# A packed input table, eight exponential slots, a last pair in three expert steps, and new engine orders in an audio tower kernel

## The chip, the cores and the metric

The kernel runs on all 8 cores of one Trainium2 chip. Each core takes 8 of the 64 batch elements, in four pairs, and no core needs another. The metric is the device time of the slowest core in microseconds (us). A core's engines are TensorE (PE, matrix products), VectorE (DVE), ScalarE (ACT), GpSimd (POOL) and SyncE (SP), which only issues DMAs here; ScalarE issues a few as well. Each engine works through its own list of instructions in order and waits for semaphores that others raise.

## The reference

x has 64 batch elements of 256 rows of 64 channels. Cut to what matters:

```python
# 1. windows of 9 rows: 248 tokens for each batch element
key, qry = x_win @ W_key, x_ctr @ W_qry
score = tanh(qry + key + b) @ v                # 9 scores for each token
h = sum(x_win * softmax(score))
# 2. attention, 8 heads of 64 channels over the 248 tokens
z = layernorm(h)
A = softmax((z @ WQ) @ (z @ WK).T / sqrt(8))
h = h + (A @ (z @ WV)) @ Wout + bout
# 3. mixture of 8 experts, the best 2 of each token
z = layernorm(h)
p = softmax of the two best of (z @ Wg.T + bg)
h = h + sum over e of p[e] * (relu(z @ W1[e].T + b1[e]) @ W2[e].T + b2[e])
```

## The kernel before, in words

A core works on four pairs p = 0 to 3 of two batch elements. Every step of a pair is a small function of TensorE that fills one or two of the eight PSUM banks, and one of VectorE or ScalarE that drains them. `PE_ORDER` names each TensorE step with its pair and first bank; `free(step, p)` waits until the last users of those banks are drained. The orders of all engines are written out by hand, as lists of calls at the end of each engine's function; these lists set the order of everything here.

The steps of a pair are:

- **Windows.** `keys_queries` (L1106) makes keys and queries from the transposed input xt; ScalarE copies them out (L507). `query_plus_key` (L298) adds them for nine window places: VectorE does it for pairs 0 and 1 (pair 0 in three parts), GpSimd's `sums(p)` for pairs 2 and 3, nine lines each. ScalarE takes the tanh (L519), `window_scores` (L1040) the products with v, `window_rows`, `softmax_shift`, `window_exp`, `softmax_norm` (L762 among others), `window_weights`, `window_spread` and `band_weights` the softmax, `window_sum` (L1017) the weighted sum.
- **First norm.** `h_rows`, `squares1`, `variance1`, GpSimd's `root(p, 0)` (L363), `norm1`, `norm1_cols`.
- **Attention.** `gram` (two), `row_max` (eight, L968, reduced by VectorE at L736), `maxima` (two: TensorE flips four row maxima, ScalarE copies them with a minus sign at L525, SyncE writes them into a row of g by DMA), `score` (eight, L940), `scores_exp` (ScalarE, L412, into one of `PROBS` slots of prob), `attend_sum` (four, L1004), `attn_sums` (ScalarE, L420, into ut), `denominators` (a DMA of a row of ut), `invert` (VectorE, L688 and L691), `inverses` (two, L1127), `normalise` (L700), `project` (L1028), `residual`.
- **Experts.** `h2_centred`, `h2_rows`, `norm2_cols` with `squares2`, `variance2`, `root(p, 1)`, `norm2`; `gate` (L980), `gate_scores`, `gate_ranks`, `gate_exp`, `gate_weights` on VectorE and ScalarE; `layer1` (eight, L929) with `relu` (L396); `layer2` (four, L992, two experts each) with `expert_out` (L405, into yt); `expert_rows` (two, L904: 16 flips of 64 columns) and VectorE's `weigh` (L711). `expert_sum` folds the weighted rows: GpSimd's for pairs 0 to 2 (L369 to L374), VectorE's for pair 3 (L719 to L724). `store` writes a pair out.

Weights are prepared at the start: `set_up_maps` (L882, from a load called maps, 384 KB) and `set_up_products`. `keep_warm(n, k)` makes k products whose result nobody reads. SyncE's first twelve DMAs and ScalarE's first three bring in everything, each engine's in the order of issue: on SyncE the transposed input of pair 0 (128 KB), tmap and ident (128 KB), maps, the other constants, the transposed inputs of pairs 2 and 3, the inputs, Wout and the expert weights; on ScalarE kq_w (128 KB), tok and the transposed input of pair 1 (128 KB).

## Time and profile before

| | |
|---|---|
| time, median of 3 runs | 196.16 us (195.16 to 196.51) |
| profiled execution | 195.6 us, span 193.8 us |
| spans of the cores | 192.0 to 193.8 us |
| TensorE busy | 177.0 us (91%) |
| VectorE busy | 116.8 us (60%) |
| ScalarE busy | 115.8 us (60%) |
| GpSimd busy | 38.1 us (20%) |
| chain that ended last, by engine | PE 79%, DVE 4%, POOL 4%, DMA 4%, ACT 3% |
| DMA moved | 4.57 MB, nearly all in the first 17 us |

The span runs from the first to the last instruction of the slowest core; the time of an execution is some 2 us longer. Busy time of TensorE is modelled, since its products overlap: a busy share near 100% says that there was always one in flight, and the step from one product to the next says how dense they are. A float32 product of 496 columns stands in the trace as two instructions.

### The profile page before, as it was taken

To read this page: it belongs to the slowest core of one execution; us is meant where nothing else is said; L and a number is where in the kernel's file an instruction comes from. 1 tells how busy PE (TensorE), PEld (TensorE's weight loads), DVE (VectorE), ACT (ScalarE), POOL (GpSimd) and SP (SyncE) were. 2 spreads that over 40 slices of the span, in tenths; PEclk is the share of its full clock that TensorE was granted. 3 is DMA by queue.
4 is the path that set the end of the run, shared out by engine and by line. 5 is a ranking of instruction groups with operands and counts; after the bars stand their busy time and mean duration, and the time that the engine had idled before them with its cause. 6 is when DMAs were issued, how large, how long until landed. Compare 5 with 4: busy or idle time off the path is not lost.

```text
span 193.8 us, 3729 instructions; the slowest of 8 cores (192.0 to 193.8 us)
## 1 busy us (share of the span) xinstructions
PE 177.0 (91%) x1544; PEld 87.5 (45%) x1544; DVE 116.8 (60%) x189; ACT 115.8 (60%) x167; POOL 38.1 (20%) x54
## 2 busy tenths in 40 slices
PE   5398788889999999999999999999999999999950
PEld 2285664353434454553444444443454454364320
DVE  5564748985648987517796583024166848449183
ACT  3158647566859662878873528558591288568510
POOL 3006526600020002100000000206132019309200
PEclk9999999999999999999999999999999999999995
DMA  5992000000000000000000000000001000000000
GB/s 98 258 319 91 3 0 5 0 5 2 2 2 7 2 0 3 2 3 3 2 0 0 8 2 0 0 3 0 3 0 31 2 0 3 26 0 5 26 0 26
DMA packets 3353, 4.57 MB, mean 24 GB/s; under 512 B 1048, under 2 KB 2568, under 8 KB 3336
## 3 DMA queue, kind: packets, MB, share of 16 engines
q1 hardware_dynamic: 2904, 4.07, 7.4%
q10 hardware_dynamic: 432, 0.26, 0.5%
q8 instruction: 12, 0.20, 0.4%
q14 instruction: 5, 0.04, 0.1%
HBM read 3.69 MB, written 0.51 MB: 22 GB/s over the span
## 4 chain that ended last, share of the span: by engine, by line
PE 79%; DVE 4%; POOL 4%; DMA 4%; ACT 3%; issue 3%; ACTq 0%; DVEq 0%; POOLq 0%
PE psum L940 14%; PE psum L1004 14%; PE psum L992 13%; PE psum L929 13%; PE psum L904 4%; DMA xt<-in_xT 4%; PE psum L1028 4%; PE psum L968 3%; POOL tanh L298 3%; ACT tanh L519 2%; PE psum L1127 2%; PE psum L1106 2%; PE psum L952 2%; PE psum L1080 2%; PE psum L882 1%
## 5 line engine op out<-in xcount | busy, mean ns | idle before, releaser
L736 DVE TENSOR_REDUCE mx<-psum 128x4 f32<-128x992 f32 x32 | 36.8, 1185 | 9.1 <-PE psum L968 9.0
L412 ACT ACTIVATE prob<-psum 124x992 f32<-124x992 f32 x32 | 30.9, 997 | 8.2 <-PE psum L940 5.9
L396 ACT ACTIVATE hid<-psum 128x992 f32<-128x992 f32 x32 | 30.5, 997 | 3.8 <-PE psum L929 3.5
L940 PE MATMUL psum<-g,nst 64*124 64x496 f32 x128 | 30.6, 588 | 0.1
L929 PE MATMUL psum<-n2st,w1g 64*128 64x496 f32 x128 | 30.4, 590 | 0.0
L363 POOL TENSOR_TENSOR stat<-stat,power 124x4 f32<-124x4 f32 x8 | 8.1, 1012 | 111.6 <-DVE stat L670 111.6
L1004 PE MATMUL psum<-prob,nn 124*64 124x496 f32 x128 | 28.8, 584 | 0.0
L992 PE MATMUL psum<-hid,w 128*64 128x496 f32 x128 | 28.6, 583 | 0.0
L405 ACT ACTIVATE yt<-psum,biases 128x496 f32<-128x496 f32 x16 | 10.7, 675 | 19.5 <-PE psum L992 19.5
L711 DVE TENSOR_TENSOR yw<-psum,comb 124x1024 f32<-124x1024 f32 x8 | 9.7, 1223 | 13.6 <-PE psum L904 13.6
L420 ACT ACTIVATE ut<-psum 128x496 f32<-128x496 f32 x16 | 9.1, 580 | 12.2 <-PE psum L1004 12.2
L929 PEld LDWEIGHTS psum<-n2st,w1g 64*128 64x128 f32 x128 | 11.1, 187 | 9.4 <-issue 6.2
L992 PEld LDWEIGHTS psum<-hid,w 128*64 128x64 f32 x128 | 8.8, 136 | 13.8 <-issue 12.4
L940 PEld LDWEIGHTS psum<-g,nst 64*124 64x124 f32 x128 | 11.0, 183 | 8.7 <-issue 5.2
L1004 PEld LDWEIGHTS psum<-prob,nn 124*64 124x64 f32 x128 | 8.4, 136 | 14.0 <-issue 13.0
L298 POOL TENSOR_TENSOR tanh<-kq 128x261 f32<-128x261 f32 x18 | 11.0, 647 | 14.3 <-PE psum L1040 14.3
L968 PE MATMUL psum<-nst,g 64*128 64x248 bf16 x128 | 12.0, 271 | 1.1 <-DVE mx L736 0.5
L700 DVE TENSOR_TENSOR utn<-psum,ut 128x992 f32<-128x992 f32 x8 | 9.3, 1189 | 5.0 <-PE psum L1127 4.9
L968 PEld LDWEIGHTS psum<-nst,g 64*128 64x128 bf16 x128 | 5.3, 95 | 12.7 <-issue 6.7
L369 POOL TENSOR_TENSOR yw<-yw 124x512 f32<-124x512 f32 x6 | 8.0, 1329 | 15.3 <-DVE yw L711 15.2
L519 ACT ACTIVATE tanh<-tanh,tok 128x756 f32<-128x756 f32 (+1 forms) x6 | 9.2, 1554 | 1.2 <-POOL tanh L298 1.2
L1106 PE MATMUL psum<-xt,kq_w 128*128 128x256 f32 x16 | 7.0, 583 | 3.0 <-DMA xt<-in_xT 3.0
(115 smaller groups left out, 211.9 us busy)
## 6 DMA issues: line engine op xcount, KB each, us to landing
w1g<-in_experts SPq DMA_DIRECT2D x1, 516.0 KB, 6.7
hid<-in_last SPq DMA_DIRECT2D x1, 516.0 KB, 8.0
w<-in_W2T SPq DMA_DIRECT2D x1, 512.0 KB, 7.6
out<-xt SPq DMA_DIRECT2D x4, 124.0 KB
prob<-in_maps SPq DMA_DIRECT2D x1, 384.0 KB, 6.9
xin<-in_x SPq DMA_DIRECT2D x1, 384.0 KB, 8.3
const<-in_const SPq DMA_DIRECT2D x1, 268.0 KB, 7.1
xt<-in_xT SPq DMA_DIRECT2D x1, 256.0 KB, 8.5
```

Source lines behind the costliest of these rows:

```text
L298: return engine.tensor_tensor(steps_of(to, [SKEWED + 1, n], [WIN, SPAN], [1, WIN]), steps_of(query, [1, n], [WIN, SPAN], [1, WIN]), steps_ ...
L396: nc.scalar.activation(hid[:, e, :, :], banks_of(f"l1_{e}", p)[:, :, 0:PAIR], ACT.Relu).then_inc(drained[f"l1_{e}"], 1)
L405: nc.scalar.activation(yt[:, ep, :], bank_of(f"l2_{ep}", p)[:, 0:PAIR], ACT.Identity, bias=b2[:, ep:ep + 1]).then_inc(drained[f"l2_{ep}"], 1)
L412: nc.scalar.activation(prob[0:HALF, prob_slot(p, i), :].rearrange("p (k n) -> p k n", k=2), banks_of(f"s{i}", p)[0:HALF, :, 0:PAIR], ACT.E ...
L519: nc.scalar.activation(of, of, ACT.Tanh, bias=tok[:, 1:2]).then_inc(tanh_done, 1)
L736: V.tensor_reduce(to[:, :, :, b], banks_of(f"mx{i}", p)[:, :, 0:PAIR].rearrange("p r (k s) -> p r k s", k=2), AX.X, ALU.max).then_inc(drai ...
L929: last = mm(banks_of(f"l1_{e}", p)[:, c, 0:PAIR], w1[rows, e, :], tokens(n2st[rows, p % 2]), start=True, stop=True)
L940: last = mm(banks_of(f"s{i}", p)[0:HALF, par, 0:PAIR], nst[rows, p % 2, b, tt, 0:HALF], g[rows, p % 2, four, :, b * TOKENS:(b + 1) * TOKEN ...
L968: last = mm(banks_of(f"mx{i}", p)[:, par, TOKENS * k:TOKENS * k + TOKENS], hi_half(g[rows, p % 2, four, k, at:at + 128]), keys, start=True ...
L992: last = mm(bank_of(f"l2_{ep}", p)[64 * par:64 * par + 64, 0:PAIR], w2[:, 2 * e + c, :], hid[:, e, c, :], start=(c == 0), stop=(c == 1))
L1004: last = mm(bank_of(f"av{i}", p)[64 * par:64 * par + 64, 0:PAIR], nn[0:HALF, p % 2, 2 * b + tt, 0:C], prob[0:HALF, prob_slot(p, 2 * i + tt ...
L1106: last = mm(bank_of("kq", p)[:, LENGTH * k:LENGTH * k + LENGTH], kq_w[:, k, :], xt[:, p, :], start=True, stop=True)
```

## The change

- **One table.** kq_w, tok, the transposed inputs xt0 to xt3, the constants and the inputs x0 to x3 are packed side by side into one tensor of 128 rows, and one tile `table`. Five ranges of its columns are loaded: load 0 (kq_w, xt0, tok; 258 KB) first on SyncE, then maps, load 2 (xt2, xt3; 256 KB), load 3 (constants and x0; 396 KB), Wout, load 4 (x1 to x3; 384 KB) and the expert weights; load 1 (xt1, tmap, ident; 256 KB) is ScalarE's only DMA. Each has a semaphore. SyncE issues ten loads instead of twelve.
- **Eight slots** for exponentials instead of six: the eight of a pair each have one of their own.
- **The last pair's expert rows** are made, weighed and summed in three steps (experts 0 to 3, then 4 and 5, then 6 and 7) instead of two of four experts.
- **New orders** of all engines and new banks; the second `keep_warm` has 9 products instead of 4.

```diff
-PROBS = 6
+PROBS = 8
...
+TABLE, LOADS = {}, [0]
+for _group in ((("kq_w", 4 * C), ("xt0", LENGTH), ("tok", 4)),
+               (("xt1", LENGTH), ("tmap", 2 * C), ("ident", 128)),
+               (("xt2", LENGTH), ("xt3", LENGTH)),
+               (("centre", C), ("spread", 256), ("band", 128), ("lower", 64), ("rankmax", 8), ("pick", 16),
+                ("x0", 4 * C)),
+               (("x1", 4 * C), ("x2", 4 * C), ("x3", 4 * C))):
...
+KEYS_LOAD, ROWS_LOAD, CONSTS_LOAD, X_LOAD = (0, 1, 2, 2), 1, 3, (3, 4, 4, 4)
...
+        def experts_of(p, pp):
+
+            return ((0, 1), (2,), (3,))[pp] if p == LAST else (2 * pp, 2 * pp + 1)
...
+        def load(eng, n):
+
+            cols = slice(LOADS[n], LOADS[n + 1])
+            eng.dma_start(table[:, cols], io["table"][:, cols]).then_inc(table_loaded[n], 16)
...
-            sp.dma_start(xt[:, 0, :], xt_v[:, 0, :]).then_inc(xt_loaded[0], 16)
-            sp.dma_start(const[:, 0:CONST_FIRST], io["const"][:, 0:CONST_FIRST]).then_inc(tmap_loaded, 16)
+            load(sp, 0)
             sp.dma_start(maps_in, io["maps"]).then_inc(maps_loaded, 16)
-            sp.dma_start(const[:, CONST_FIRST:], io["const"][:, CONST_FIRST:]).then_inc(const_loaded, 16)
-            sp.dma_start(xt[:, 2:PAIRS, :], xt_v[:, 2:PAIRS, :]).then_inc(xt_loaded[2], 16)
-            sp.dma_start(xin[:, 0], io["x"][:, 0]).then_inc(x_loaded[0], 16)
+            load(sp, 2)
+            load(sp, 3)
             sp.dma_start(wo_in, io["Wout"].rearrange("(h p) c -> p h c", p=128)).then_inc(wo_loaded, 16)
-            sp.dma_start(xin[:, 1:], io["x"][:, 1:]).then_inc(x_loaded[1], 16)
+            load(sp, 4)
...
-            sums(2); root(0, 0); root(1, 0); sums(3); root(2, 0); root(0, 1); root(3, 0); root(1, 1); root(2, 1)
...
+            sums(2); sums(3); root(0, 0); root(1, 0); root(2, 0); root(0, 1); root(3, 0); root(1, 1)
...
-            act.dma_start(kq_w[:, :, :].rearrange("p k u -> p (k u)"), io["W_kq"]).then_inc(kq_loaded, 16)
-            act.dma_start(tok[:, :], io["tok"]).then_inc(tok_loaded, 16)
-            act.dma_start(xt[:, 1, :], xt_v[:, 1, :]).then_inc(xt_loaded[1], 16)
+            load(act, 1)
...
-            keys_queries(0); keys_queries(1); window_tanh(0, 0); set_up_maps(); window_tanh(0, 1); window_tanh(0, 2)
-            keys_queries(2); score_rows(0); window_tanh(1); window_exp(0); score_rows(1); window_weights(0)
...
+            keys_queries(0); window_tanh(0, 0); keys_queries(1); window_tanh(0, 1); window_tanh(0, 2)
+            keys_queries(2); score_rows(0); set_up_maps(); window_tanh(1); window_exp(0); keys_queries(3)
...
+                V.tensor_tensor(yw[:, pp % 2, :, 0:n].rearrange("p par ep q c -> p par (ep q) c"),
+                                banks_of("yn", 2 * p + pp)[0:HALF, :, 0:4 * n * C].rearrange("p par (m c) -> p par m c", c=C),
+                                comb[:, p % 2, :, eps[0]:eps[0] + n, :].rearrange("p par ep (q o) -> p par (ep q) o", o=1)
+                                .broadcast_to([HALF, 2, 4 * n, C]), ALU.mult).then_inc(drained["yn"], 1)
...
+                n = len(experts_of(p, pp))
+                link(V.tensor_tensor(yw[:, pp % 2, 0, 0:n], yw[:, pp % 2, 0, 0:n], yw[:, pp % 2, 1, 0:n], ALU.add))
+                if n == 2:
+                    link(V.tensor_tensor(yw[:, pp, 0, 0], yw[:, pp, 0, 0], yw[:, pp, 0, 1], ALU.add))
...
-            keys_queries(3); window_rows(0); keep_warm(1, 4); window_scores(1); window_weights(0); window_rows(1)
+            keys_queries(3); window_rows(0); keep_warm(1, 9); window_scores(1); window_weights(0); window_rows(1)
...
-            weigh(0, 0); variance2(2); norm2(2); gate_scores(1); weigh(0, 1); invert(3); normalise(3, 0)
...
+            residual(2); variance2(2); norm2(2); invert(3); weigh(0, 1); normalise(3, 0); normalise(3, 1)
...
-            layer1(3, 4); layer1(3, 6); layer2(3, 0); layer2(3, 1); layer2(3, 2); expert_rows(3, 0); layer2(3, 3)
-            expert_rows(3, 1)
+            layer2(2, 3); layer2(3, 0); expert_rows(2, 1); layer1(3, 6); expert_rows(3, 0); layer2(3, 2)
+            layer2(3, 3); expert_rows(3, 1); expert_rows(3, 2)
```

The orders are told by the built programs better than by these lists. ScalarE at its start, before (L507 copies keys and queries, L519 is the tanh, L532 the maps' copy, L428 the score rows, L447 the softmax's exponential):

```order
L507 ACTIVATE kq<-psum 128x2x256 x2
L519 ACTIVATE tanh<-tanh,tok 128x3x252
L532 ACTIVATE utn<-psum 128x512
L519 ACTIVATE tanh<-tanh,tok 128x3x252 x2
L507 ACTIVATE kq<-psum 128x2x256
L428 ACTIVATE sc<-psum 128x63
L519 ACTIVATE tanh<-tanh,tok 128x9x252
L447 ACTIVATE sexp<-sexp 63x72
```

and with the change (the same in this order are L514, L526, L539, L435 and L454):

```order
L514 ACTIVATE kq<-psum 128x2x256
L526 ACTIVATE tanh<-tanh,table 128x3x252
L514 ACTIVATE kq<-psum 128x2x256
L526 ACTIVATE tanh<-tanh,table 128x3x252 x2
L514 ACTIVATE kq<-psum 128x2x256
L435 ACTIVATE sc<-psum 128x63
L539 ACTIVATE utn<-psum 128x512
L526 ACTIVATE tanh<-tanh,table 128x9x252
L454 ACTIVATE sexp<-sexp 63x72
```

The second copy of keys and queries has moved behind the first tanh, and the maps' copy from between the parts of pair 0's tanh to just ahead of pair 1's.

GpSimd after its first memsets, before (L298 is a line of `sums`, L363 a `root`, L369 and L370 begin an `expert_sum`):

```order
L352 MEMSET rden 128x248
L298 ISA
L298 TENSOR_TENSOR tanh<-kq 128x261 x9
L363 TENSOR_TENSOR stat<-stat,power 124x4 x2
L298 TENSOR_TENSOR tanh<-kq 128x261 x9
L363 TENSOR_TENSOR stat<-stat,power 124x4 x5
L369 TENSOR_TENSOR yw<-yw 124x512
L370 TENSOR_TENSOR yw<-yw 124x256
```

and with the change (L307, L370, L376, L377):

```order
L359 MEMSET rden 128x248
L307 ISA
L307 TENSOR_TENSOR tanh<-kq 128x261 x18
L370 TENSOR_TENSOR stat<-stat,power 124x4 x6
L376 TENSOR_TENSOR yw<-yw 124x512
L377 TENSOR_TENSOR yw<-yw 124x256
```

The sums of pair 3 have moved ahead of the first two roots.

VectorE at its end, from the last `weigh` of pair 3's experts 0 to 3, before (L711 weighs, L719 and L720 fold, L724 adds to the result):

```order
L711 TENSOR_TENSOR yw<-psum,comb 124x1024
L719 TENSOR_TENSOR yw<-yw 124x512
L720 TENSOR_TENSOR yw<-yw 124x256
L724 TENSOR_TENSOR xt<-h,yw 124x256
L711 TENSOR_TENSOR yw<-psum,comb 124x1024
L719 TENSOR_TENSOR yw<-yw 124x512
L720 TENSOR_TENSOR yw<-yw 124x256
L724 TENSOR_TENSOR xt<-xt,yw 124x256
```

and with the change (L718, L727, L729, L733):

```order
L718 TENSOR_TENSOR yw<-psum,comb 124x1024
L727 TENSOR_TENSOR yw<-yw 124x512
L729 TENSOR_TENSOR yw<-yw 124x256
L733 TENSOR_TENSOR table<-h,yw 124x256
L718 TENSOR_TENSOR yw<-psum,comb 124x2x256
L727 TENSOR_TENSOR yw<-yw 124x256
L733 TENSOR_TENSOR table<-table,yw 124x256
L718 TENSOR_TENSOR yw<-psum,comb 124x2x256
L727 TENSOR_TENSOR yw<-yw 124x256
L733 TENSOR_TENSOR table<-table,yw 124x256
```

The second weigh of 1024 elements with its two folds has become two of 512 elements with one fold of 256 each, so there are two more instructions.

## Rows read from the trace of the kernel before

**Rows 1.** Windows (from:to, us; engines' busy us and count; granted clock; DMA share; GB/s).
```profile
60.00:80.00 20.00, 20.00 (x174) 10.04 (x172) 16.09 (x17) 12.68 (x21) 1.01 (x1) 1.00 0.01 3
```

**Rows 2.** Chain of waits, whole span (start us, duration us, what).
```profile
27.01 1.02 POOL stat L363
...
31.81 5.48 POOL tanh L298 x9
37.32 2.19 ACT tanh L519
...
41.69 2.76 PE psum L940 x12
...
53.03 5.14 PE psum L1004 x24
```

**Rows 3.** Timeline at the tail (start, duration us, engine, line, op, tiles; idle before).
```profile
186.08 0.67 ACT L405 ACTIVATE yt<-psum,biases 128x496 f32<-128x496 f32 x1 [1.71 <-PE psum L992]
...
186.90 0.69 PE L904 MATMUL psum<-const,yt 64*124 64x64 f32 x16 [0.87 <-ACT yt L405]
187.72 1.23 DVE L711 TENSOR_TENSOR yw<-psum,comb 124x1024 f32<-124x1024 f32 x1 [0.50 <-PE psum L904]
188.98 0.69 DVE L719 TENSOR_TENSOR yw<-yw 124x512 f32<-124x512 f32 x1
189.71 0.42 DVE L720 TENSOR_TENSOR yw<-yw 124x256 f32<-124x256 f32 x1
190.17 0.43 DVE L724 TENSOR_TENSOR xt<-xt,yw 124x256 f32<-124x256 f32 x1
```

**Rows 4.** Timeline of core 1, TensorE, 12 to 15 us.
```profile
12.96 1.33 PE L1040 MATMUL psum<-tanh,vplace 128*32 128x63 f32 x72
```

**Rows 5.** Timeline of core 6, the first 17 us.
```profile
1.66 0.43 SPq L306 DMA_DIRECT2D prob<-in_maps  x1
...
3.83 2.02 PE L1106 MATMUL psum<-xt,kq_w 128*128 128x256 f32 x4
...
5.95 0.60 ACT L507 ACTIVATE kq<-psum 128x512 f32<-128x512 f32 x1 [1.91 <-PE psum L1106]
6.58 2.75 DVE L298 TENSOR_TENSOR tanh<-kq 128x783 f32<-128x783 f32 x3 [1.86 <-ACT kq L507]
...
10.67 2.77 PE L882 MATMUL psum<-const,prob 128*128 128x128 f32 x12
...
11.41 0.92 ACT L519 ACTIVATE tanh<-tanh,tok 128x756 f32<-128x756 f32 x1
...
14.92 1.37 PE L1040 MATMUL psum<-tanh,vplace 128*32 128x63 f32 x72
...
16.24 1.13 PE L1106 MATMUL psum<-xt,kq_w 128*128 128x256 f32 x4
```

**Rows 6.** Spans and granted clocks of the cores.
```profile
core 1: 192.0 us, clock 0.978
...
core 6: 193.8 us, clock 0.987
```

**Rows 7.** The page, part 2: GB/s in 40 slices of 4.84 us.
```profile
GB/s 98 258 319 91 3 0 5 0 5 2 2 2 7 2 0 3 2 3 3 2 0 0 8 2 0 0 3 0 3 0 31 2 0 3 26 0 5 26 0 26
```

**Rows 8.** The page, part 6: DMA issues (KB each, us to landing).
```profile
prob<-in_maps SPq DMA_DIRECT2D x1, 384.0 KB, 6.9
```

**Rows 9.** Timeline, 30 to 48 us.
```profile
37.82 0.39 PE L904 MATMUL psum<-const,mx 128*32 128x128 f32 x2
```

**Rows 10.** Instructions of the tile sn (ns min/median/max).
```profile
L762 DVE TENSOR_TENSOR sn<-sn x8: 226/228/574, 19.6 to 55.2; 63x72 f32<-63x72 f32 x8
```

**Rows 11.** Timeline, 136 to 152 us.
```profile
137.72 0.58 ACT L420 ACTIVATE ut<-psum 128x496 f32<-128x496 f32 x1 [0.99 <-PE psum L1004]
...
143.54 1.68 DVE L688 RECIPROCAL rden<-den 16x248 f32<-16x248 f32 x1
...
147.12 0.64 PE L1127 MATMUL psum<-rden,pick 128*64 128x248 bf16 x8 [0.28 <-DVE rden L691]
```

More of the change, by code:

```diff
@@ L582, in _ @@
+            relu(3, 0); expert_out(2, 0); relu(3, 1); relu(3, 5); relu(3, 4); gate_exp(3); expert_out(2, 3)
+            expert_out(3, 1); expert_out(3, 0); relu(3, 7); relu(3, 6); expert_out(3, 2); expert_out(3, 3)
         @block.vector
@@ new lines, in _ @@
+            layer1(0, 5); row_max(3, 5); score(2, 1); row_max(3, 6); score(2, 3); row_max(3, 7); score(2, 5)
+            row_max(3, 4); score(2, 7); attend_sum(2, 1); inverses(1, 1); inverses(1, 0); layer2(0, 2)
+            attend_sum(2, 3); project(1); attend_sum(2, 0); maxima(3, 1); maxima(3, 0); h2_centred(1)
+            attend_sum(2, 2); layer2(0, 3); layer2(0, 1); h2_rows(1); score(3, 7); norm2_cols(1); score(3, 5)
+            score(3, 1); score(3, 4); gate(1); expert_rows(0, 0); layer1(1, 5); score(3, 0); score(3, 2)
@@ L1266 @@
     arrays = {
-        "W_kq": keys_queries,
-        "tok": lay(np.tile(np.stack([np.asarray(L0_tok_v), np.asarray(L0_tok_b)], 1), (2, 1))),
         "maps": lay(np.concatenate([
```

252 lines of the change are left out of this document (122 added, 130 removed), and 59 rows, old and new, of the table PE_ORDER.

## The prediction

> **What bounds the kernel now.** I read three things in order: where TensorE is dense, what happens before that, and what happens after its last product. From 60 to 80 us TensorE is busy 20.00 of 20 us at a granted clock of 1.00 [rows 1]. Busy spans are modelled, so I check the rate: in the chain of waits 24 products of 496 columns take 5.14 us, 0.214 us each [rows 2], which is one column a cycle of 2.4 GHz (0.207 us), and nothing stands between them. The chain runs on such stretches from the first score at 41.69 us [rows 2] to the last second-layer product, which ends at about 186.0 us [rows 3]. Those 144.3 us are work that the change does not touch: it makes the same products in another order. Only three things can move the time: the start, the tail, and new holes in the dense part.
>
> That the start passes through to the end can be read between cores. Core 1 begins the first window scores (L1040, pair 0) at 12.96 us [rows 4], core 6 at 14.92 us [rows 5]: 1.96 us apart. Their spans are 192.0 and 193.8 us [rows 6], 1.8 us apart. Of a microsecond at the start, nine tenths are found again at the end.
>
> **The start, on core 6.** Call E the end of pair 0's window scores, 14.92 + 1.37 = 16.3 us [rows 5]. In the kernel before, ScalarE has keys_queries(1) ahead of the first tanh; that copy needs the second transposed input, so the first tanh starts at 11.41 us although VectorE began its sums at 6.58 us [rows 5]. Now the order is copy, tanh, copy, tanh, tanh, and the second input is in load 1, the first of the other queue. Steps:
> - Load 0 (258 KB) and load 1 (256 KB) must share the engines where 384 KB stood before (three 128 KB loads). The second slice of the page moved 258 GB/s [rows 7]: 130 KB more are 0.5 us. Bounds: 0 if longer rows move better, 2.3 us at the rate of the maps load (384 KB in 6.9 us [rows 8]). I take 0.4, by the slice, and start keys_queries(0) at 4.2 us, not 3.83.
> - Its result is copied 2.12 us after its start (5.95 - 3.83), VectorE starts 0.63 us later and needs 0.9 us a third (2.75/3) [rows 5]: first tanh at 7.9 us, with a short step between. Three tanh of 0.92 us and the copy of 0.60 us [rows 5] end at 7.9 + 3.4 = 11.3 us; the last third of the scores takes 0.5 us more: E can't be below 11.8 us.
> - TensorE has keys_queries(1), the maps, keys_queries(2), then the scores. The maps load was issued at 1.66 us and took 6.9 us [rows 5, 8]: 8.6 us. It keeps its place behind the same bytes (642 KB of its queue, 256 KB of the other, to 640 and 257 KB before), so I leave it there. Before, TensorE only reached it at 10.67 us. Then maps 2.6 us and keys_queries(2) 1.7 us if they go at the pace of the rows at 3.83 and 10.67 us (1.2 GHz, whatever the granted clock says), half of that at the pace of the row at 16.24 us, where the same four products take 1.13 and not 2.02 us [rows 5]. Slow: 8.6 + 2.6 + 1.7 + 1.4 = 14.3 us. Fast: the maps are no limit and E is 11.8 us.
> - So E lies between 11.8 and 14.3 us. TensorE has almost no hole from its first product to the maps now, where it stood between the end of keys_queries(0), 5.85 us, and the second input's landing; but the slowest of eight cores counts. I take 12.9, a little under the middle: **3.4 us gained**.
>
> After E three terms of my own reading:
> - ScalarE now has set_up_maps between score_rows(0) and tanh(1). That copy has the shape of the keys-queries copy, 0.60 us [rows 5], and its queue holds tanh(1), window_exp(0) and the whole softmax of pair 0. Five more warming products before scores(1), 0.2 us each, end 0.5 us after tanh(1) but still before window_weights(0), which waits longer for the softmax: hidden by it. Together **0.75 us lost**; bounds 0.2 and 1.2.
> - GpSimd now does sums(3) before root(0). Two sums of 5.5 us each [rows 2] from E on end at E + 11.2; root(0) began at 27.01 = E + 10.7 [rows 2], and is itself 0.75 us later now, E + 11.4. So the root is not held up, by 0.2 us. What it buys: tanh(3) (2.19 us, from 37.32 [rows 2]) stood before the copy of the first row maxima, which were flipped by 38.2 us [rows 9], but copied at 39.5; the first score came 2.2 us after that copy (DMA of the maxima) at 41.69 [rows 2]. Without tanh(3) there, 1.3 us. VectorE must then deliver the next four maxima earlier too and has no slack left for it, so I take half: **0.7 us gained**, bounds 0 and 1.3.
> - GpSimd's sums(3) now run while VectorE does the softmax of pair 1. The tensor op L762 takes 0.228 us alone and 0.574 us beside GpSimd [rows 10]: two of them, 0.7 us, all but 0.1 us behind set_up_products on TensorE. At nothing; without that cover 0.7 us. The Trainium skill (SBUF — State Buffer, Who interferes with whom) says that a VectorE instruction with two SBUF inputs and a GpSimd one that reads SBUF lock each other out for a whole instruction. The trace agrees (0.574 to 0.228); by the full lock, for one line of GpSimd's sums (5.5 us for nine, 0.6 us) at a bad moment, the sum would be 0.6 us higher.
>
> Start in sum: 3.4 - 0.75 + 0.7 = 3.35 us.
>
> **The dense part.** I followed what each engine has queued ahead of a TensorE step. Eight exponential slots instead of six only take waits away from ScalarE, and its idle time is no bound here: nothing. The one place where distance shrinks much is pair 3's denominators. Before, the last ut copy began at 137.72 us and the inverses at 147.12, 9.4 us later [rows 11], while TensorE had 36 products of 0.208 us and 1.2 us of flips to do, 8.7 us: it stood 0.7. Now three layer1 and two layer2 (28 products, 5.8 us) and 1.3 us of flips lie between, 7.1 us. The chain itself changes: its ut copy ended at 138.3, and a small DMA with its wait took 2.2 us for the maxima (39.5 to 41.69 [rows 2]), so the denominators were there by 140.5; the reciprocal began at 143.54 [rows 11], since weigh(0,1) stood ahead of it: 3.0 us. Now invert(3) comes first, and instead the ut copy waits about 1.0 us behind h2_rows(2) and its flips. 9.4 - 3.0 + 1.0 = 7.4 us against 7.1, then weigh(0,1) stands between invert(3) and the normalisation: 1.2 us more for project(3), of which layer2(1,1) and (1,2) cover nearly all. 0.3 to 1.0 us, against 0.7 before. For this and its like I take **0.3 us lost**; bounds 0 and 2.4 (no wait saved on VectorE). Also, relu(3,3) now heads ScalarE's queue until layer2(2,1) is made, with expert_out(2,2) behind it; TensorE has layer1(3,2) and (3,0) to do meanwhile, so nothing.
>
> **The tail.** Let T be the end of the last second-layer product, 186.0 us. Before: copy 0.7, flips 0.7, weigh 1.23, fold 0.69, fold 0.42, add 0.43 [rows 3]: last add ends at 190.6 = T + 4.6. Now the last pair's experts 4-5 and 6-7 come apart. VectorE is free at about T + 0.5 (weigh(3,0) and its sums end there); the rows of step 1 are ready at T + 0.4. Weigh of half the size: 0.69 us (a 512-element fold; half of 1.23 is the lower bound 0.62), add 0.42, add 0.43, with links 1.6 us: T + 2.1. The rows of step 2 are ready at T + 1.3, so VectorE, not TensorE, sets the end: again 1.6 us, T + 3.7. **0.9 us gained**; bounds 0.4 (one more semaphore round for each added link) and 1.3. The store after it stays.
>
> **Sum.** The profiled execution took 195.6 us (span 193.8). 195.6 - 3.35 - 0.9 + 0.3 = 191.65; its median of runs is 0.56 us above (196.16): **192.2 us**.
>
> **The rivals.**
> 1. *Slow pace through the start.* TensorE stays at the half pace of rows 3.83 and 10.67 until E on the slowest core, as core 6 does before, whose maps go at 1.2 GHz and end at 13.4 us [rows 5]. E is 14.3: 1.4 us given back, 193.6 us. For: one late core of eight is enough. Against: TensorE has lost its hole. The Trainium skill (TensorE: Matmul & The Clock Gate, What's actually happening) says the clock has two levels, rises after sustained work and that the point varies from run to run, and between cores 1 and 6 the start does differ [rows 4, 5]; by that rule this is the time. Chance 0.20.
> 2. *Holes in the dense part.* The new orders leave less distance somewhere; the denominators of pair 3 stall 2.4 us, or as much in sum over several places. 194.5 us. For: VectorE and ScalarE are in order, and one late step holds all behind it. Against: my reading of distances. Chance 0.20.
> 3. *Slower: the maps load.* It stands second in its queue, and TensorE's third step now reaches it first. If load 0's and load 1's longer rows or the denser start push its landing from 8.6 us, E is landing + 5.7. The gains of start and tail are eaten at E = 17.1, a landing at 11.4 us; at 12.5 us the kernel takes 197.3. Against: same bytes ahead of it, 6.9 us before. Chance 0.05.
> 4. *More than forecast:* E near 11.8 on all cores and the full 1.3 us at the first score: 190.5 us. Chance 0.10.
>
> The forecast itself has 0.45, and its own range is 191.3 to 193.1.
>
> **Numbers.** The range of 8 in 10 goes from rival 4 to rival 2: 190.3 to 194.9. About 1% is what can be told from no change: 194.2 and 198.1 us. Below 194.2 are the forecast, rival 4, nearly all of rival 1 and the better half of rival 2: 0.83. Within: the rest of 2 and half of 3, 0.14. Slower 0.03.
>
> **What would show it.** Right: the first tanh at 8 us and pair 0's scores over by 13 us on core after core; set_up_maps' copy just before tanh(1); the first score at about 38.5 us; TensorE dense from there; last add about 3.7 us after the last second-layer product, VectorE without a pause in it. Wrong: keys_queries(0) later than 5 us; maps waited for beyond 9 us; root(0) held by sums(3); stalls of over 1 us before inverses(3,0) or in the row maxima of pair 1.

## The result, and the profile after

| | median of runs (us) | profiled execution (us) | its slowest core (span, us) | spans of the cores (us) |
|---|---|---|---|---|
| before (the runs beside it) | 195.94 | 195.6 | core 6, 193.8 | 192.0 to 193.8 |
| after | 193.12 | 193.67 | core 1, 191.9 | 188.3 to 191.9 |

The ratio is 0.986, 95% interval 0.983 to 0.990: the change makes the kernel 1.4% faster, 2.7 us by the ratio. 192.2 us was forecast, with a range of 190.3 to 194.9, so the sum lay 0.9 us low. Its terms lay further off, in both directions.

The start of the slowest core after, as its timeline has it (start, duration, engine, line, operation, tiles; idle time before it and what ended it). L1116 is `keys_queries`, L891 `set_up_maps`, L1050 `window_scores`, L526 `window_tanh`.

```profile
6.87 3.78 PE L1116 MATMUL psum<-table 128*128 128x256 f32 x8 [2.83 <-DMA table<-in_table]
...
9.04 0.60 ACT L514 ACTIVATE kq<-psum 128x512 f32<-128x512 f32 x1 [5.00 <-PE psum L1116]
...
10.44 2.72 PE L891 MATMUL psum<-table,prob 128*128 128x128 f32 x12
10.68 0.93 ACT L526 ACTIVATE tanh<-tanh,table 128x756 f32<-128x756 f32 x1 [1.04 <-DVE tanh L307]
...
13.00 1.03 PE L1116 MATMUL psum<-table 128*128 128x256 f32 x4
13.96 1.20 PE L1050 MATMUL psum<-tanh,vplace 128*32 128x63 f32 x72
```

The first row begins at 6.87 us where the row of before that answers to it began at 3.83 [rows 5], and the wait in front of it is for load 0. The order of ScalarE is as meant (copy, tanh, copy, tanh, tanh), but it starts 3.1 us late. The second input, though, came no later than the first: both `keys_queries` are one unbroken piece of 3.78 us. E is 13.96 + 1.20 = 15.16 us, against 16.29.

The page's part 6 says how long load 0 was under way (KB, us from issue to landing):

```profile
table<-in_table SPq DMA_DIRECT2D x1, 258.0 KB, 6.1
...
prob<-in_maps SPq DMA_DIRECT2D x1, 384.0 KB, 6.5
```

Over the eight cores that first row begins at 5.00, 6.87, 4.46, 6.09, 6.27, 4.86, 6.36 and 4.96 us, and the spans follow it (188.8, 191.9, 188.3, 190.1, 190.1, 189.5, 190.9 and 188.9 us).

Behind E, the chain of waits (start, duration, what) up to the first gram product (L961), and from there to the first score product (L949):

```profile
17.64 0.42 DVE utn L652
18.06 0.43 DVE utn L652
18.52 0.23 DVE ssum L762
...
20.92 0.43 PE psum L1066 x4
...
30.25 1.12 PE psum L961 x4
...
34.19 2.08 ACT tanh L526
...
40.52 2.55 PE psum L949 x12
```

The chain counts a step only from the end of the step ahead of it, and ends of products are modelled. The start of a product is not, so the marks below are taken from timelines. These matter here: `window_weights(0)` and the first gram product before, and after the exponential of pair 0 (L454) and the first score:

```profile
20.84 0.42 PE L1056 MATMUL psum<-const,sn 63*96 63x63 f32 x4 [0.64 <-DVE sn L762]
```

```profile
30.05 1.94 PE L952 MATMUL psum<-nst,a_w 64*128 64x496 f32 x8 [0.35 <-ACT nst L461]
```

```profile
17.91 0.25 ACT L454 ACTIVATE sexp<-sexp 63x72 f32<-63x72 f32 x1
...
40.36 2.72 PE L949 MATMUL psum<-g,nst 64*124 64x496 f32 x12
```

`window_weights(0)` (L1066) comes 5.76 us after E where it was 4.55 us before. VectorE's copies of the maps, which the change put behind softmax_shift(0) (L652 are the last two), lie on the chain and end at 18.50 us. ScalarE's copy holds up tanh(1) and with it the exponential of pair 0, which ends at 18.16 us, so VectorE's are the later of the two. The first gram product is 1.33 us later behind E than before (15.09 against 13.76 us). The last leg, from the first gram product to the first score, has no GpSimd sums in it any more: its tanh(3) starts at 34.19 us and not at 37.32 [rows 2], and the leg takes 10.11 instead of 11.64 us. The two nearly cancel: the first score is 25.2 us behind E, and 25.4 before (41.69 - 16.29).

The tail, as VectorE's timeline has it (L846 to L849 are `gate_weights`, L718 `weigh`, L727 and L729 its folds, L733 the last add):

```profile
179.60 1.23 DVE L718 TENSOR_TENSOR yw<-psum,comb 124x1024 f32<-124x1024 f32 x1 [4.16 <-PE psum L913]
180.74 0.18 DVE L846 TENSOR_TENSOR rank<-rank,gexp 124x32 f32<-124x32 f32 x1
...
181.39 0.91 DVE L849 TENSOR_TENSOR comb<-rank,gmax 124x32 f32<-124x32 f32 x1
182.34 1.23 DVE L718 TENSOR_TENSOR yw<-psum,comb 124x1024 f32<-124x1024 f32 x1
...
185.35 0.69 DVE L718 TENSOR_TENSOR yw<-psum,comb 124x512 f32<-124x512 f32 x1
...
186.99 0.69 DVE L718 TENSOR_TENSOR yw<-psum,comb 124x512 f32<-124x512 f32 x1
...
188.17 0.43 DVE L733 TENSOR_TENSOR table<-table,yw 124x256 f32<-124x256 f32 x1
```

VectorE has no pause from 179.60 us to the end. The last second-layer product ends at T = 184.3 us; the last add at 188.60, T + 4.3, against T + 4.6 [rows 3]. VectorE stood idle for 4.16 us before `weigh(2, 1)`, and then did `gate_weights(3)` (1.6 us), which could have gone into that pause.

### The profile page after: what moved, and what is told of

Its sections match the earlier page's. It is cut to its first block, busy times and chain, and to the rows that moved or that the text cites. A ratio compares the mean times of both kernels' runs of the same rounds, so it can differ in the third digit from the quotient of the medians.

```text
span 191.9 us, 3733 instructions; the slowest of 8 cores (188.3 to 191.9 us)
## 1 busy us (share of the span) xinstructions
PE 176.5 (92%) x1549; PEld 87.8 (46%) x1549; DVE 116.9 (61%) x191; ACT 115.7 (60%) x167; POOL 37.8 (20%) x54
## 4 chain that ended last, share of the span: by engine, by line
PE 83%; DVE 8%; DMA 3%; ACT 3%; issue 1%; ACTq 0%; DVEq 0%
PE psum L949 14%; PE psum L1013 14%; PE psum L938 14%; PE psum L1001 12%; PE psum L977 4%; PE psum L1038 4%; PE psum L913 4%; DMA table<-in_table 3%; PE psum L1116 3%; PE psum L961 2%; PE psum L1137 2%; PE psum L1090 2%; PE psum L1050 2%; DVE yw L718 1%; PE psum L891 1%
## 5 line engine op out<-in xcount | busy, mean ns | idle before, releaser
L745 DVE TENSOR_REDUCE mx<-psum 128x4 f32<-128x992 f32 x32 | 36.9, 1185 | 12.5 <-PE psum L977 12.1
L949 PE MATMUL psum<-g,nst 64*124 64x496 f32 x128 | 31.7, 590 | 0.0
L370 POOL TENSOR_TENSOR stat<-stat,power 124x4 f32<-124x4 f32 x8 | 8.2, 1026 | 102.2 <-DVE stat L675 102.2
L1001 PEld LDWEIGHTS psum<-hid,w 128*64 128x64 f32 x128 | 8.6, 136 | 14.2 <-issue 13.3
L949 PEld LDWEIGHTS psum<-g,nst 64*124 64x124 f32 x128 | 10.6, 182 | 7.0 <-issue 4.2
L376 POOL TENSOR_TENSOR yw<-yw 124x512 f32<-124x512 f32 x6 | 7.9, 1314 | 29.2 <-DVE yw L718 29.2
L718 DVE TENSOR_TENSOR yw<-psum,comb 124x1024 f32<-124x1024 f32 (+1 forms) x9 | 9.9, 1105 | 6.0 <-PE psum L913 5.9
L307 POOL TENSOR_TENSOR tanh<-kq 128x261 f32<-128x261 f32 x18 | 11.0, 653 | 13.1 <-PE psum L1050 13.1
L977 PEld LDWEIGHTS psum<-nst,g 64*128 64x128 bf16 x128 | 5.6, 95 | 13.7 <-issue 7.7
L526 ACT ACTIVATE tanh<-tanh,table 128x756 f32<-128x756 f32 (+1 forms) x6 | 9.2, 1554 | 1.0 <-DVE tanh L307 1.0
L1116 PE MATMUL psum<-table 128*128 128x256 f32 x16 | 5.9, 523 | 2.8 <-DMA table<-in_table 2.8
```

The source lines that it names most:

```text
L307: return engine.tensor_tensor(steps_of(to, [SKEWED + 1, n], [WIN, SPAN], [1, WIN]), steps_of(query, [1, n], [WIN, SPAN], [1, WIN]), steps_ ...
L718: V.tensor_tensor(yw[:, pp % 2, :, 0:n].rearrange("p par ep q c -> p par (ep q) c"), banks_of("yn", 2 * p + pp)[0:HALF, :, 0:4 * n * C].re ...
L745: V.tensor_reduce(to[:, :, :, b], banks_of(f"mx{i}", p)[:, :, 0:PAIR].rearrange("p r (k s) -> p r k s", k=2), AX.X, ALU.max).then_inc(drai ...
L949: last = mm(banks_of(f"s{i}", p)[0:HALF, par, 0:PAIR], nst[rows, p % 2, b, tt, 0:HALF], g[rows, p % 2, four, :, b * TOKENS:(b + 1) * TOKEN ...
L977: last = mm(banks_of(f"mx{i}", p)[:, par, TOKENS * k:TOKENS * k + TOKENS], hi_half(g[rows, p % 2, four, k, at:at + 128]), keys, start=True ...
L1001: last = mm(bank_of(f"l2_{ep}", p)[64 * par:64 * par + 64, 0:PAIR], w2[:, 2 * e + c, :], hid[:, e, c, :], start=(c == 0), stop=(c == 1))
```

## The experiments

Three marks are read from the timeline of each trace, on its slowest core: E, the start S of the first score product, and the end of the last add. The table gathers them; the texts below take the kernels one by one. Each ratio is to the kernel before, run beside it. (In its chain the changed kernel's S is 40.52 us, which gives the 1.37 us of an expectation below; in its timeline it is 40.36.)

| kernel | ratio (95%) | E | S | S - E | last add | last add - S |
|---|---|---|---|---|---|---|
| before | 1 | 16.29 | 41.69 | 25.4 | 190.60 | 148.9 |
| s6_table: table alone | 0.994 (0.992 to 0.996) | 15.35 | 40.73 | 25.4 | 189.64 | 148.9 |
| s10_orders: orders alone | 0.995 (0.993 to 0.997) | 15.92 | 41.18 | 25.3 | 189.46 | 148.3 |
| after | 0.986 (0.983 to 0.990) | 15.16 | 40.36 | 25.2 | 188.60 | 148.2 |
| s11_table_one: table, one queue | 0.980 (0.978 to 0.981) | 12.76 | 38.17 | 25.4 | 187.07 | 148.9 |
| s2_onequeue: after, one queue | 0.972 (0.969 to 0.975) | 11.62 | 36.88 | 25.3 | 185.09 | 148.2 |
| best3: with four edits | 0.967 (0.965 to 0.970) | 11.58 | 36.45 | 24.9 | 184.20 | 147.8 |

**s2_onequeue: load 1 leaves the other queue.** Why is load 0 late?

```diff
             load(sp, 0)
+            load(sp, 1)
             sp.dma_start(maps_in, io["maps"]).then_inc(maps_loaded, 16)
...
-            load(act, 1)
```

> The changed kernel with load 1 issued by SyncE behind load 0 instead of by ScalarE beside it; load 0 stays whole (258 KB). Theory A in the form that all bytes in flight beside load 0 delay it: load 0 has the DMA engines for itself, keys_queries(0) starts at 4.0 to 4.5 us, ratio about 0.98. Rival B (the size of load 0 itself, or its rows, make it late whatever runs beside it): keys_queries(0) still between 4.5 and 6.9 us, and keys_queries(1) not sooner, ratio 0.986 or worse.

190.26 us, ratio 0.972: another 2.9 us, the largest step of this study. The list of its DMA issues (KB, us to landing), and the start of its slowest core, in two fences:

```profile
table<-in_table SPq DMA_DIRECT2D x1, 258.0 KB, 3.1
```

```profile
3.94 2.86 PE L1116 MATMUL psum<-table 128*128 128x256 f32 x8
...
7.42 1.60 PE L891 MATMUL psum<-table,prob 128*128 128x128 f32 x12 [0.63 <-DMA prob<-in_maps]
...
10.42 1.20 PE L1050 MATMUL psum<-tanh,vplace 128*32 128x63 f32 x72
```

The same 258 KB take 3.1 us and not 6.1, all eight cores begin between 3.83 and 4.15 us, and their spans lie within 0.8 us of each other (187.5 to 188.3). The first row again holds both inputs' products: load 1, now issued behind load 0, was hardly late for its own use. That is Theory A, and the time fell by more than it had said (0.972, not 0.98). So what ran beside the first load delayed it, on the slowest core by 3 us. In the changed kernel the packets of the two queues alternate, and the maps' packets, of the first queue, run from 4.0 us while load 0's last ones still run at 6.0. The edit takes both load 1 and the maps from load 0's side, and no run parts the two. The Trainium skill (DMA: Bandwidth & Descriptors, Issuing engines are not separate DMA queues) says that transfers started by different engines run on the same 16 DMA engines and interleave, so that starting them in parallel saves only the issuing time. The trace agrees that they interleave, and here the saved issue (about 0.4 us) went with a first landing 3 us later.

**s1_split: the first load cut in two.** Is it instead the length of load 0?

```diff
-for _group in ((("kq_w", 4 * C), ("xt0", LENGTH), ("tok", 4)),
+for _group in ((("kq_w", 4 * C), ("tok", 4)), (("xt0", LENGTH),),
```

(its first part on ScalarE's queue ahead of load 1, the second on SyncE's)

> The changed kernel with its first load cut in two: kq_w and tok (130 KB) go first on ScalarE's queue, xt0 (128 KB) first on SyncE's; load 1 follows on ScalarE's. Nothing else moves. Theory A (the bytes that must be in before the first product set the start: 258 KB on one queue with 256 KB beside it landed at 6.8 us on core 1 of the changed kernel, 128 KB each at 3.8 to 4.3 in the kernel before): keys_queries(0) starts at 4.0 to 4.5 us on every core, pair 0's scores end 2 us sooner on the slowest core, and since nine tenths of that pass on, the time falls by 1.5 to 2 us to about 191.3, a ratio to before near 0.976. Rival B (the landing is late for another reason, such as the wide rows of the table, and the cut changes nothing): keys_queries(0) between 4.5 and 6.9 us, ratio 0.986. Rival C (the landing is not the limit, since the maps load and the pace of TensorE stand next): first product early, but scores end no sooner, ratio 0.986.

193.91 us, ratio 0.989 (0.986 to 0.992): no better than the changed kernel. Its core 5, the slowest:

```profile
4.17 2.05 PE L1117 MATMUL psum<-table 128*128 128x256 f32 x4
...
7.98 2.07 PE L1117 MATMUL psum<-table 128*128 128x256 f32 x4 [1.76 <-DMA table<-in_table]
9.85 2.77 PE L892 MATMUL psum<-table,prob 128*128 128x128 f32 x12
12.41 1.87 PE L1117 MATMUL psum<-table 128*128 128x256 f32 x4
```

`keys_queries(0)` is early, at 3.85 to 4.69 us on the eight cores, as Theory A had it, but the 191.3 us of that theory did not follow: load 1 (6.8 us from issue to landing by the page) now holds `keys_queries(1)`. It only changed which of the loads on two queues was late. The maps and `keys_queries(2)` behind it then took 2.77 and 1.87 us, where they took 2.72 and 1.03 in the changed kernel, so that E is no earlier (15.41 us).

**s6_table and s10_orders: the two halves of the change alone.** The first has the table, its loads and the eight slots with all the orders and the two tail steps of before; the second has the new orders, slots and steps with the loads cut and queued as before:

```diff
-            load(sp, 0)
+            load(sp, 2)
+            load(sp, 4)
...
-            load(act, 1)
+            load(act, 0)
+            load(act, 1)
+            load(act, 3)
```

(here 0 is `kq_w`, 1 `tok`, 2 and 3 the first two inputs, 4 the maps' columns with `ident`)

> The packed table with its five ranges, both queues and eight slots, but every order of the engines as before the change and two steps for the last pair. Theory (load 0 lands later beside load 1, the orders alone gave what was gained): keys_queries(0) starts at 4.5 to 6.9 us and not 3.8 to 4.3 us, E (the end of pair 0's window scores) is no earlier than before on the slowest core, 15.5 to 17 us, since ScalarE still waits for keys_queries(1) ahead of the first tanh; first score 11.6 us behind the first gram as before. Ratio 0.997 to 1.012. Rival (the packing itself gave the gain): ratio 0.986 to 0.990 and E near 15.

> The orders, the eight slots and the three steps of the changed kernel, but with nine loads cut, ordered and put on the two queues as before the change. Theory (only the table moves E, the orders give 0.6 us in the dense part and 0.2 us in the tail): keys_queries(1) still waits for the second input's landing at 8.0 to 9.0 us, the maps and keys_queries(2) follow it on TensorE, and E on the slowest core is 15.9 to 16.4 us as before, however early the first tanh is; first score E + 25.2 to 25.5; ratio 0.994 to 0.997. Rival (the new order of ScalarE's start is what gained): E by 15.2 us or less on the slowest core, ratio 0.986 to 0.990.

The table alone gave more than I allowed (0.994, where 0.997 to 1.012 stood): I had looked at load 0 alone. In the kernel before it was `keys_queries(1)` that waited, to 8.0 to 9.0 us, and in the packed form both inputs are there by 6.7 us on the slowest core. The second input is what the next steps need, so a first load that is 3 us late still makes E 0.9 us earlier (15.35). The orders alone came out at 0.995, as the theory had it: on the slowest core the first tanh is already at 8.36 us and helps little (E 15.92 against 16.29 us), since TensorE waits for the second input and the maps and `keys_queries(2)` follow.

```profile
8.36 0.93 ACT L526 ACTIVATE tanh<-tanh,table 128x756 f32<-128x756 f32 x1 [1.04 <-DVE tanh L305]
8.86 2.08 PE L1118 MATMUL psum<-table 128*128 128x256 f32 x4 [2.24 <-DMA table<-in_table]
...
14.71 1.21 PE L1052 MATMUL psum<-tanh,vplace 128*32 128x63 f32 x72
```

What the orders give besides lies behind S: 148.2 to 148.3 us from the first score to the last add, and 148.9 without them, in every pair of kernels of the table and on all eight cores of each. Half of it is the dense part and half the tail, 0.3 us each in s10_orders, where the theory had 0.6 and 0.2. Together the halves make 0.989 multiplied out, and 0.986 was measured; the intervals (0.983 to 0.990) don't tell the two apart.

**s11_table_one: the table on one queue with the old orders.** Are the orders worth something at the start once the loads are early?

> The packed table on SyncE's queue alone (load 1 behind load 0), with every order of the engines, the maps' place and the two tail steps as before the change. Theory (with early loads the order copy, tanh, copy, tanh, tanh of ScalarE is worth something): keys_queries(0) starts at 3.8 to 4.3 us, but the first tanh waits for keys_queries(1)'s copy, 8.2 to 8.6 us, E is 12.2 to 12.9 us against 11.3 with the new orders; ratio 0.979 to 0.984, against 0.972 of the new orders with this queue. Rival (the orders are worth nothing at the start): E near 11.4 us, ratio 0.974 to 0.978.

0.980 and E = 12.76 us, as the theory had it, though its first tanh is even earlier than I wrote, 7.69 us: E is 1.1 us later than in s2_onequeue with the new orders (11.62). On two queues the same step is 0.2 us (15.35 to 15.16). But each of these pairs compares two single cores, whose loads and pace differ. Counted from each core's first product, and as the median of the eight cores, E comes 8.1 us later with the old orders and 7.5 with the new ones on two queues, and 8.2 and 7.5 on one queue. So the new orders are worth 0.6 to 0.7 us of the start with either queueing of the table. The ratios agree: 0.994 to 0.986 on two queues and 0.980 to 0.972 on one are 1.5 us each, of which 0.8 to 0.9 us lie behind E. With the old loads (s10_orders) they are worth 1.0 us, of which 0.8 lie behind E, so some 0.2 us of the start.

**s5_pool: GpSimd's sums(3) put back.** What brought the last leg before S?

```diff
-            sums(2); sums(3); root(0, 0); root(1, 0); root(2, 0); root(0, 1); root(3, 0); root(1, 1)
+            sums(2); root(0, 0); root(1, 0); sums(3); root(2, 0); root(0, 1); root(3, 0); root(1, 1)
```

> The changed kernel with one step moved: GpSimd does sums(3) behind root(1,0) again, as before the change; tanh(3) keeps its new place on ScalarE. Theory: what brought the first score 1.37 us nearer to the first gram product is that tanh(3) no longer waits for sums(3) ahead of the copy of the first row maxima. Then the sums end near 36 us again, tanh(3) (2.2 us) and what stands behind it end later, and the first score comes 1.3 to 2.5 us later than 40.4 us while the first gram stays at 30.2: ratio to the kernel before 0.993 to 0.998, against 0.986 of the changed kernel. Rival: the other orders of VectorE (row maxima) brought it, and the first score comes within 0.4 us of 40.4: ratio 0.984 to 0.989.

199.37 us, ratio 1.018 (1.015 to 1.020): 6.2 us slower than the changed kernel by the ratios, over twice what I allowed. Its chain:

```profile
31.85 5.48 POOL tanh L307 x9
37.36 2.19 ACT tanh L526
39.55 0.89 ACT g L506
...
42.15 2.05 PE psum L1050 x72
...
46.19 2.56 PE psum L949 x12
```

sums(3) ends at 37.3 us as it did before [rows 2], but the orders of ScalarE and TensorE now have `gram_out(1, 0)` and the whole of pair 3's window scores behind tanh(3) and ahead of the first score, so S is at 46.0 us. Part of it is the clock. The windows of the same core (columns: from:to, us; busy us and count of PE, PEld, DVE, ACT and POOL; granted clock; DMA share; GB/s):

```profile
38.00:40.00 2.00, 0.00 (x0) 0.00 (x0) 0.00 (x0) 2.00 (x2) 0.00 (x0) 0.84 0.00 0
...
42.00:44.00 2.00, 2.00 (x74) 1.88 (x72) 1.41 (x2) 0.90 (x2) 0.00 (x0) 0.50 0.01 4
```

TensorE stood idle for 4.14 us, from 36.35 to 40.49 us; within that time the granted clock fell to 0.50 (1.2 GHz), and it stayed there until 46 us: the window scores (L1050) take 2.05 us where the changed kernel's at 38.25 us took 1.13. So the theory's direction holds (with the new orders sums(3) has to come early) and its size doesn't; that one step alone brought the shorter last leg can't be read from it, because undone alone it leaves a mix of orders that is worse than either.

**s4_maps: the maps' copies earlier.**

```diff
-            keys_queries(2); score_rows(0); set_up_maps(); window_tanh(1); window_exp(0); keys_queries(3)
+            keys_queries(2); set_up_maps(); score_rows(0); window_tanh(1); window_exp(0); keys_queries(3)
...
-            ...; sums(1); softmax_shift(0); set_up_maps()
+            ...; sums(1); set_up_maps(); softmax_shift(0)
```

> The changed kernel with the maps' copies moved forward: on ScalarE set_up_maps ahead of score_rows(0), where it idles 0.6 us, on VectorE ahead of softmax_shift(0), where it idles 1.4 us. Theory: the two places of the maps' copies cost 0.8 us between pair 0's scores and window_weights(0) (5.8 us in the changed kernel, 4.6 before), 0.45 on ScalarE and 0.35 on VectorE; the time falls by 0.7 us, ratio about 0.9825. Rival: VectorE's longer softmax instructions beside GpSimd's sums make the difference and the copies are hidden; ratio 0.986.

192.67 us, ratio 0.983 (0.981 to 0.986), 0.3% under the changed kernel's; the two intervals overlap. The ratio is the one that the theory named, but not by its mechanism. The softmax of pair 0 was done at 19.3 us on the slowest core (E = 13.82), but TensorE was not free for it:

```profile
16.64 2.06 PE L881 MATMUL psum<-rden 128*128 128x496 bf16 x9 [1.65 <-DVE sexp L755]
18.62 1.20 PE L1050 MATMUL psum<-tanh,vplace 128*32 128x63 f32 x72
19.76 0.42 PE L1066 MATMUL psum<-table,sn 63*96 63x63 f32 x4
```

The softmax is only 0.2 us nearer to E than in the changed kernel (E + 5.5, not + 5.7). VectorE's sums(1) end at 14.4 us here, after E, so copies ahead of softmax_shift(0) are in its way too; in the kernel before they ended at 14.2 us, 2.1 us ahead of E. Nine warming products (L881) and pair 1's scores, which now start later, stand ahead of `window_weights(0)` and take over the rest: E + 5.9 us, no earlier than without the edit.

**s3_tail: gate_weights(3) into VectorE's pause.**

```diff
-            ...; weigh(2, 0); weigh(2, 1); gate_weights(3)
+            ...; weigh(2, 0); gate_weights(3); weigh(2, 1)
```

> The changed kernel with gate_weights(3) ahead of weigh(2,1) on VectorE; nothing else. In the changed kernel VectorE stands 4.2 us before weigh(2,1) (179.6 us on core 1), and gate_weights(3) then takes 1.6 us (180.74 to 182.30) at the head of a chain without a pause up to the last add at 188.60, 4.3 us after the last second-layer product. Theory: this order, not the number of small instructions, ate the tail's gain: weigh(3,0) starts 1.5 us sooner, the last add comes 3.6 to 3.8 us after the last second-layer product, the time falls by 0.6 us, ratio about 0.983. Rival: the tail waits for TensorE's flips anyway and nothing changes, ratio 0.986.

192.79 us, ratio 0.984 (0.981 to 0.986). The last add ends at 187.6 us, T + 3.8, against T + 4.3, and so on all eight cores: half a microsecond, and with it the 0.9 us of the forecast (T + 3.7) nearly whole. The gap between the two ratios is of the size of the theory's 0.6 us, but their intervals overlap.

**s7_steps: the three steps alone, on the kernel before.**

> The kernel before with one part of the change: the last pair's experts 4 to 7 are weighed in two steps and not in one; orders and loads as before. Theory (VectorE sets the tail): weigh(3,0) and its sums end at 187.2 us, 0.5 us before the rows of the one big step were ready; that half microsecond is all that a first small step can use, and its own cost is two weighs of 0.69 and two pairs of 0.42 and 0.43 us for one of 1.23, 0.69, 0.42, 0.43: 3.1 for 2.8 us. 0.1 to 0.3 us gained, last add at T + 4.3 to 4.5 (T is the end of the last second-layer product), ratio 0.998 to 1.000. Rival (the forecast's tail term): last add at T + 3.7, 0.9 us gained, ratio 0.995.

195.76 us, ratio 0.999 (0.998 to 1.001). The two small steps on VectorE:

```profile
186.49 0.43 DVE L734 TENSOR_TENSOR xt<-h,yw 124x256 f32<-124x256 f32 x1
186.95 0.69 DVE L719 TENSOR_TENSOR yw<-psum,comb 124x512 f32<-124x512 f32 x1
...
189.78 0.43 DVE L734 TENSOR_TENSOR xt<-xt,yw 124x256 f32<-124x256 f32 x1
```

The first starts the moment the sums before it end, and the last add ends at 190.21 us, T + 4.5 (T = 185.72): 0.1 us gained. Cutting a step helps by as much as the engine behind it stands idle ahead of the uncut one, here 0.50 us [rows 3], less what the cut adds. In s3_tail the tail is 0.8 us shorter than before, and the orders are why: TensorE makes `expert_rows(3, 0)` ahead of the last two second-layer steps and not of the last one, so that VectorE is through with it at T + 0.4 us, where it is at T + 1.2 here.

**s9_slots: eight exponential slots alone**, `PROBS = 8`.

> The kernel before with eight exponential slots instead of six and nothing else. Theory (six were no limit): no difference, ratio 0.998 to 1.002. Rival (ScalarE's exponentials waited for a free slot and TensorE for them): ratio below 0.997.

195.87 us, ratio 0.999 (0.998 to 1.001): no difference.

**best3: one queue, earlier copies, four warming products, gate_weights(3) in the pause.**

```diff
-            keys_queries(3); window_rows(0); keep_warm(1, 9); window_scores(1); window_weights(0); window_rows(1)
+            keys_queries(3); window_rows(0); keep_warm(1, 4); window_scores(1); window_weights(0); window_rows(1)
```

(and the edits of s2_onequeue, s4_maps and s3_tail)

> The changed kernel with four edits together: load 1 behind load 0 on SyncE's queue and nothing on ScalarE's; the maps' copies earlier on ScalarE and VectorE; four warming products and not nine ahead of scores(1); gate_weights(3) ahead of weigh(2,1). Theory: each took away a cost of its own, so they add: the one queue's run took 190.3 us, the tail's edit is worth 0.4 to 0.7 and the maps' 0.5 to 1.0 us: 188.8 us, ratio 0.962 to 0.967; window_weights(0) at E + 4.6 to 5.0, last add at T + 3.6 to 3.8. Rival: with E near 11.3 us the sums of GpSimd set the first gram or the first score, and the maps' edit brings nothing more: ratio 0.968 to 0.971.

189.63 us, ratio 0.967 (0.965 to 0.970), 3.3% under the kernel before and 1.9% under the changed one, the fastest here. It lies between the theory (0.962 to 0.967) and the rival (0.968 to 0.971), and its marks say why: the tail's 0.5 us are there (last add T + 3.8), but `window_weights(0)` is at E + 5.4 and not at E + 4.6 to 5.0, and S - E is only 0.3 us shorter than in the changed kernel. With E at 11.6 us VectorE's sums(1) end after it, at 12.1, the maps' copies hold it to 13.7, and exp(0) stands behind tanh(1) on ScalarE until 14.3.

**best4: exp(0) ahead of tanh(1), VectorE's maps copies behind softmax_norm(0).**

```diff
-            keys_queries(2); set_up_maps(); score_rows(0); window_tanh(1); window_exp(0); keys_queries(3)
+            keys_queries(2); score_rows(0); set_up_maps(); window_exp(0); window_tanh(1); keys_queries(3)
...
-            ...; sums(1); set_up_maps(); softmax_shift(0); softmax_norm(0); softmax_shift(1); ...
+            ...; sums(1); softmax_shift(0); softmax_norm(0); set_up_maps(); softmax_shift(1); ...
```

> The kernel with the four edits, and pair 0's softmax ahead of what it does not need: ScalarE does window_exp(0) before window_tanh(1), VectorE's maps copies go behind softmax_norm(0). There the chain went E (11.6), VectorE's sums(1) to 12.1, maps copies to 13.8, shift 14.3, exp(0) 14.3 behind tanh(1), window_weights(0) 17.0, window_weights(1) 21.3. Theory: exp(0) at 12.6, tanh(1) 12.9 to 15.1, scores(1) to 16.3, window_weights(0) at 16.3 to 16.4 behind them on TensorE, window_weights(1) at 20.0 to 20.4; first score and end 1.0 us earlier: about 188.6 us, ratio 0.961 to 0.963. Rival (scores(1) comes 0.7 us later than before, or GpSimd's sums set the first gram): ratio 0.966 to 0.968 as without it.

194.01 us, ratio 0.990 (0.988 to 0.991): 4.4 us slower than best3, which neither text foresaw. Five cores of the profiled execution have best3's span (187.2 to 187.8 us); core 3 has 192.6:

```profile
core 3: 192.6 us, clock 0.959
core 4: 187.2 us, clock 0.990
```

On both cores TensorE does the same (four warming products, 1.37 us idle, scores(1)). Core 3, in windows, and its rows:

```profile
16.00:17.00 1.00, 1.00 (x52) 1.00 (x56) 0.96 (x4) 0.40 (x1) 1.00 (x3) 0.67 0.10 41
17.00:18.00 1.00, 1.00 (x35) 0.83 (x28) 0.42 (x1) 0.09 (x1) 0.62 (x2) 0.50 0.04 17
...
29.00:30.00 1.00, 1.00 (x8) 0.78 (x9) 0.80 (x3) 0.11 (x1) 0.00 (x0) 0.50 0.00 0
30.00:31.00 1.00, 0.91 (x16) 0.59 (x16) 0.08 (x1) 0.67 (x2) 0.00 (x0) 1.00 0.00 0
```

```profile
13.59 1.01 PE L881 MATMUL psum<-rden 128*128 128x496 bf16 x4 [0.58 <-DVE sexp L755]
15.97 1.84 PE L1050 MATMUL psum<-tanh,vplace 128*32 128x63 f32 x72 [1.37 <-ACT tanh L527]
```

The granted clock falls to 0.50 during scores(1) and stays for 13 us, although TensorE is busy nearly all the time; S comes at 41.56 us on this core, and at 36.25 on core 4. In each of five executions one or two cores stood at such a clock (0.959), not always the same ones. The warming products start 0.58 us after `window_rows(0)` where best3 starts them 1.56 us after, right ahead of scores(1): the edit moved them off the pause that they should fill. That this placing, and not the sum of idle time, is the cause wasn't tried. On the undisturbed cores S is no earlier than in best3 (36.1 to 36.3 us, against 36.1 to 36.5), where 1.0 us was expected: shift(0) starts only at 12.7 us, behind `keys_queries(3)` (1.06 us) and the flips on TensorE.

## Why the prediction came out as it did

The bound was read rightly: the time of TensorE from S to the last second-layer product hardly moves (144.34 to 143.98 us), and most of the change is in the start. That the time landed in the range is in good part luck, for the terms were off by more than their sum. Against the sum, with the slowest core of each execution:

| term | forecast (gain, us) | measured |
|---|---|---|
| E | 3.4 | 1.1 |
| E to the first gram product | -0.75 | -1.33 |
| first gram product to S | 0.7 | 1.53 |
| dense part | -0.3 | 0.36 |
| tail | 0.9 | 0.31 |
| sum | 3.95 | 2.0 |

- **E, the step that failed.** "I take 0.4, by the slice, and start keys_queries(0) at 4.2 us, not 3.83" took load 0's delay by its bytes. It began at 4.46 to 6.87 us, and later than 5 us, the prediction's own sign of being wrong, on four of the eight cores. The bytes were no trouble (s2_onequeue: the same 258 KB in 3.1 us); what delayed them was the transfer on the other queue, with the maps' packets let in beside them. I allowed up to 2.3 us for it, and the slowest core took 3.0. The step's other numbers did better: from the first product to E the forecast had 8.7 us (12.9 - 4.2), and the slowest core took 8.3, five others 7.5. E "can't be below 11.8 us" is 0.2 us too high: s2_onequeue has it at 11.62.
- **The maps** were never waited for in the changed kernel, against rival 3. They went at the slow pace on the slowest core (2.72 us), as rival 1 had it, but `keys_queries(2)` behind them at the fast one (1.03 us), so that rival's 14.3 us isn't what made E 15.16.
- **After E**: the mechanism (maps' copies in the softmax's way) is on the chain, and the loss of 1.33 us is beyond the bound of 1.2. The prediction left out that VectorE's copies had moved too (1.7 us until 18.5); they, and not ScalarE's, are the last thing that the softmax waits for. Of the 1.2 us up to `window_weights(0)` some 0.8 are these copies, and 0.4 are the first operation of the normalisation, which took 0.65 us beside GpSimd's sums and 0.24 before. No run got the 1.2 us back (s4_maps nothing, best3 0.3), so this split is read from the rows, not shown by a run.
- **The first score**: forecast as half of 1.3 us because VectorE would have no slack. All of it came, and 0.2 us more; what brought it is argued from the chain, since s5_pool did not settle it.
- **Dense part**: -0.3 was wrong in sign. The prediction reckoned with a stall of 0.7 us before the inverses of pair 3; the row itself shows 0.28 [rows 11], and it is the only idle time of TensorE between S and T on that core. It went away: the row of after that answers to it has no idle time before it. From S to T that makes 0.36 us, on all eight cores and with either set of loads, so it comes from the orders.

```profile
146.47 0.61 PE L1137 MATMUL psum<-rden,pick 128*64 128x248 bf16 x8
```

- **Tail** (0.31 us, under the bound of 0.4): "VectorE is free at about T + 0.5" missed that `gate_weights(3)` had been put behind `weigh(2, 1)`, 1.6 us in a stretch that then has no pause. s3_tail gives back 0.5 us.
- **Slots**: nothing, as forecast (s9_slots).

Errors of both signs met: E, the copies and the tail were set 3.4 us too good, the first score and the dense part 1.5 us too bad. For the profiled execution that leaves 2.0 us (191.65 forecast, 193.67 measured); the medians lie only 0.9 us apart by luck again, because the sum's step from the one to the other, 0.56 us up, went the other way: the profiled execution of after was the slowest of its five, 0.55 us above their median.
